# Graph network with gated updates on one core: the two residual rows summed ahead on GpSimd, the output stored group by group, two unused strips ahead of two tiles

## What was changed

A strip of 192 bytes is allocated ahead of `parts`, and one of 64 bytes between `parts` and `wide`; nothing reads or writes them. The rows of x1 and h2 are loaded group by group after the first gate of layer 0, into tiles that the MLP has left, and GpSimd sums them there. In the last layer the transposes of groups 0, 1 and 2 go behind the gates of chunks 2, 3 and 4, that of group 3 behind the last aggregation and ahead of the gate of chunk 5, and groups 4 to 6 stay behind the gate of chunk 6. VectorE adds the summed rows in one operation a group, and SyncE stores each group after it.

```diff
+    h2, x1_rows, spare_tile, second_rows = kept or (None,) * 4
+    if not one_by_one:
+        sb("parts_lead", [P, 48], F32)
     parts = None if one_by_one else sb("parts", [P, T, 2, P], F32R)
+    if not one_by_one:
+        sb("wide_lead", [P, 16], F32)
     wide = sb("wide", [P, RING, FIVE, W], F32R)
...
 def layer_pe(pe, l, begun, more, output):
...
             agg_pe(pe, l, c)
             if c < S - 1:
                 gate_pe(pe, l, c - 1)
+            if not more and c >= 3:
+                output(pe, range(c - 3, c - 2))
         if more:
             m_groups_pe(pe, l + 1, range(0, 2))
         gate_pe(pe, l, S - 2)
         if more:
             m_groups_pe(pe, l + 1, range(2, early - 1))
-        else:
-            output(pe, range(0, 2))
         gate_pe(pe, l, S - 1)
         if more:
             m_groups_pe(pe, l + 1, range(early - 1, early))
         else:
-            output(pe, range(2, G))
+            output(pe, range(S - 3, G))
...
 def layer_other(engine, l, begun, more, widen, sums, cell, messages, output):
...
             if c < S - 1:
                 cell(engine, l, c - 1)
+                if output and c >= 3:
+                    output(engine, range(c - 3, c - 2))
         if more:
             messages(engine, l + 1, range(0, 2))
         cell(engine, l, S - 2)
         if more:
             messages(engine, l + 1, range(2, early - 1))
         elif output:
-            output(engine, range(0, 2))
+            output(engine, range(S - 4, S - 3))
         cell(engine, l, S - 1)
...
         elif output:
-            output(engine, range(2, G))
+            output(engine, range(S - 3, G))
...
+    def sum_rows(g):
+        if g < 6:
+            return (x1_rows if g < 3 else h2)[:, g % 3, :, :]
+        return spare_tile[:, 0, 0:P].rearrange("p (j f) -> p j f", f=P)
+
+    def staged(g):
+        return second_rows[:, g % 2, :].rearrange("p (j f) -> p j f", f=P)
+
+    def rows_again_sp(sp):
+
+        sp.wait_ge(g_ready, 1)
+        for s, n in rows_stored:
+            sp.wait_ge(s, n)
+        for g in range(G):
+            if g >= 2:
+                sp.wait_ge(both_summed, g - 1)
+            for to, dram in ((sum_rows(g), x1_dram), (staged(g), h2_dram)):
+                for n, a, k in spans(g):
+                    sp.dma_start(to[0:n, 0:k, :], dram[P * a:P * a + n * k, :].rearrange("(t p) f -> p t f", p=n)
+                                 ).then_inc(rows_again[g % 2], 16)
+
+    def rows_out_sp(sp):
+        for g in range(G):
+            sp.wait_ge(out_rows, g + 1)
+            for n, a, k in spans(g):
+                sp.dma_start(out[P * a:P * a + n * k, :].rearrange("(t p) f -> p t f", p=n), sum_rows(g)[0:n, 0:k, :]
+                             ).then_inc(stored, 16)
+        sp.wait_ge(stored, 16 * G)
+
+    def rows_sum_pool(pool):
+        for g in range(G):
+            pool.wait_ge(rows_again[g % 2], 32 * (g // 2 + 1))
+            for n, a, k in spans(g):
+                nc.gpsimd.tensor_tensor(sum_rows(g)[0:n, 0:k, :], sum_rows(g)[0:n, 0:k, :], staged(g)[0:n, 0:k, :], ALU.add
+                                        ).then_inc(both_summed, 1)
+
+    def rows_out_pe(pe, groups):
+        for g in groups:
+            pe.wait_ge(x_new, S * pl.L + chunk_of(g))
+            if g >= 2:
+                pe.wait_ge(out_rows, g - 1)
+            for t in tiles(g):
+                mm = nc.tensor.transpose(mP[g % 2][:, (t - 4 * g) * P:(t - 4 * g + 1) * P],
+                                         xT[:, t * P:(t + 1) * P], w["ident"][:, :])
+            mm.then_inc(turned, 1)
+
+    def rows_out_dve(dve, groups):
+        dve.wait_ge(both_summed, G)
+        for g in groups:
+            dve.wait_ge(turned, g + 1)
+            for n, a, k in spans(g):
+                nc.vector.tensor_tensor(sum_rows(g)[0:n, 0:k, :], mP[g % 2][0:n, 0:k * P].rearrange(
+                    "p (t f) -> p t f", f=P), sum_rows(g)[0:n, 0:k, :], ALU.add).then_inc(out_rows, 1)
+
     def layers_sp(sp):
...
+            folds_sp(sp, 0, 1)
+            rows_again_sp(sp)
+            folds_sp(sp, 1, pl.L)
+            rows_out_sp(sp)
...
-            layers_other(dve, widen_dve, None, gate_dve, m_groups_dve, output_dve)
+            layers_other(dve, widen_dve, None, gate_dve, m_groups_dve, rows_out_dve)
```

More of the change, by code:

```diff
@@ L105, in gnn_kernel @@
         with ExitStack() as inner:
-            second, rows_stored, h2, folds = mlp(nc, pl, w, sems, xT, weight, x, h1_dram, run_dram, x1_dram, h2_dram, fold_dram,
+            second, rows_stored, kept, folds = mlp(nc, pl, w, sems, xT, weight, x, h1_dram, run_dram, x1_dram, h2_dram, fold_dram,
                                           shared, banks, inner, "", edge_sems)
@@ L112, in gnn_kernel @@
                 third, start = layers(nc, pl, w, sems, counts, xT, high, fold_dram, x1_dram, h2_dram, out,
-                                      rows_stored, shared, banks, innermost, "", None, edge_sems, h2)
+                                      rows_stored, shared, banks, innermost, "", None, edge_sems, kept)
             run_together(nc, first, second, start, third)
@@ L1517, in mlp @@
     rows_stored = [(rows_out[g % 3], 2 * total(g, 3)) for g in range(G - 3, G)]
-    return Stage([ahead_sp, mlp_sp], mlp_pool, mlp_act, mlp_pe, mlp_dve), rows_stored, h2, Folds(
+    return Stage([ahead_sp, mlp_sp], mlp_pool, mlp_act, mlp_pe, mlp_dve), rows_stored, (h2, xr, u_in, act1), Folds(
         fold_turned_pe, fold_turned_act, folded_pe, folded_act, folded)
@@ L1723, in layers @@
 def layers(nc, pl, w, sems, counts, xT, high, fold_dram, x1_dram, h2_dram, out, rows_stored, shared, banks, ctx, tag="",
-           one_by_one=None, edge_sems=None, h2=None):
+           one_by_one=None, edge_sems=None, kept=None):
     T, last, S, W, G = pl.tiles, pl.last, pl.steps, pl.width, pl.groups
@@ L2039, in layers_pe @@
             layer_pe(pe, l, False, True, None)
-        layer_pe(pe, pl.L - 1, False, False, output_pe)
+        layer_pe(pe, pl.L - 1, False, False, rows_out_pe)
     def layers_other(engine, widen, sums, cell, messages, output):
@@ L2133, in spans, with folds_sp @@
         return found + ([(last, full, 1)] if b > full else [])
-    def folds_sp(sp):
-        for l in range(pl.L):
+    def folds_sp(sp, first, end):
+        for l in range(first, end):
             if l:
@@ L2141, in output_sp @@
     def output_sp(sp):
-        if not one_by_one:
-            sp.wait_ge(wide_used, RING + five_of(pl.L, 0, 0))
         for s, n in rows_stored:
@@ L2191, in output_pool @@
             add_x1(nc.gpsimd, g).then_inc(summed, 1)
-    def layers_sp(sp):
-        folds_sp(sp)
-        output_sp(sp)
+    rows_again = [sem(f"rows_again{i}") for i in range(2)]
+    both_summed = sem("both_summed")
+    out_rows = sem("out_rows")
+    def sum_rows(g):
[4 more added lines that the diff above has]
+        return second_rows[:, g % 2, :].rearrange("p (j f) -> p j f", f=P)
@@ L2197, in layers_act, with layers_pool @@
+    def layers_sp(sp):
+        if one_by_one:
+            folds_sp(sp, 0, pl.L)
+            output_sp(sp)
+        else:
+            folds_sp(sp, 0, 1)
+            rows_again_sp(sp)
+            folds_sp(sp, 1, pl.L)
+            rows_out_sp(sp)
+    def layers_pool(pool):
+        if one_by_one:
+            output_pool(pool)
+        else:
+            rows_sum_pool(pool)
     def layers_act(act):
@@ L2207, in layers_dve @@
         else:
-            layers_other(dve, widen_dve, None, gate_dve, m_groups_dve, output_dve)
+            layers_other(dve, widen_dve, None, gate_dve, m_groups_dve, rows_out_dve)
     start = Start(pe_ahead, first_pe, first_dve, act_ahead, dve_ahead, first_act)
-    return Stage([layers_sp] if one_by_one else [twins_sp, layers_sp], output_pool, layers_act,
+    return Stage([layers_sp] if one_by_one else [twins_sp, layers_sp], layers_pool, layers_act,
                  general_pe if one_by_one else layers_pe, layers_dve), start
```

## What the kernel has to compute

```python
edge_index = jnp.stack([src, dst])
h = jnp.maximum(_layernorm(x), 0.0)
x = x + _L0_gnn_ref(h, edge_index, edge_weight, w1, b1, w2, b2, eps)      # x1
h = jnp.maximum(_layernorm(x), 0.0)                                       # first features of the layers, h2
x = x + _L1_gnn_ref(h, edge_index, weight, w_ih, w_hh, b_ih, b_hh)

def _L1_gnn_ref(node_embed, ...):
    x = node_embed
    for l in range(4):
        m = x @ weight[l]
        agg = segment_sum(m[src], dst)
        x = gru_cell(agg, x, w_ih, w_hh, b_ih, b_hh)
    return x + node_embed
```

## The kernel as it stood

| | |
|---|---|
| median of three executions | 1037.04 us (1035.6 to 1040.61) |
| profiled execution, its own time | 1037.78 us |
| its span | 1036.1 us |
| mean granted TensorE clock | 0.876 of full speed |
| busy: TensorE / VectorE / ScalarE / GpSimd | 756.4 / 705.4 / 665.2 / 430.2 us |
| the layers' matmuls of counts and parts (L1877) | 1372, 294.8 us busy |
| GpSimd's sums at the end (L2184) | 5, 6.9 us busy |

### One profiled run, no edit

The page is one execution under the profiler, slowest core; times in us unless marked ns, Lnnn a source line. Parts: engine busy times, 40 slices in busy tenths (PEclk is TensorE's granted clock), DMA queues, the critical chain, the costliest instruction groups (busy, mean ns, idle before and its releaser), DMA issues. The chain is left out here.

```text
span 1036.1 us, 14019 instructions
## 1 busy us (share of the span) xinstructions
PE 756.4 (73%) x3781; PEld 526.8 (51%) x3781; DVE 705.4 (68%) x1957; ACT 665.2 (64%) x1504; POOL 430.2 (42%) x448
## 2 busy tenths in 40 slices
PE   1254466556565656575657999999999999999992
PEld 1011134324343434343314777778776878688761
DVE  8899888879978987699897743365345444554423
ACT  5887666677657764867774885557565666566530
POOL 2777777777777777677777200000000000000002
PEclk9999877866876787679756999999999999999996
DMA  6653333333333333233334500000000000000024
GB/s 186 165 165 100 102 105 102 102 105 106 109 104 103 115 102 102 84 103 115 102 122 139 150 20 1 1 9 1 1 1 3 5 0 0 0 9 0 1 68 120
DMA packets 61743, 75.82 MB, mean 73 GB/s; under 512 B 11266, under 2 KB 39701, under 8 KB 61672
## 3 DMA queue, kind: packets, MB, share of 16 engines
q1 hardware_dynamic: 47944, 46.87, 14.2%
q0 software_dynamic: 13728, 28.14, 10.8%
HBM read 40.22 MB, written 34.58 MB: 72 GB/s over the span
## 5 line engine op out<-in xcount | busy, mean ns | idle before, releaser
L490 POOL DMA_INDIRECT rows<-h_rows,idx x400 | 388.0, 970 | 144.7 <-issue 106.9
L705 PE MATMUL bank<-hot_cnt,hot_src 128*128 128x500 bf16 x416 | 170.8, 506 | 223.3 <-DVE hot_cnt L1009 148.5
L1877 PE MATMUL bank<-wide,parts 128*128 128x448 f32 x1372 | 294.8, 373 | 0.9 <-ACT parts L1827 0.5
L1877 PEld LDWEIGHTS bank<-wide,parts 128*128 128x128 f32 x1372 | 256.6, 188 | 31.8 <-issue 7.4
L1851 ACT CAST wide<-counts 128x1344 fp32r<-128x1344 uint8 x140 | 182.4, 1314 | 50.3 <-PE bank L1877 45.5
L2184 POOL TENSOR_TENSOR counts<-counts 128x512 f32<-128x512 f32 x5 | 6.9, 1401 | 440.4 <-DMA counts<-x_rows 440.4
L705 PEld LDWEIGHTS bank<-hot_cnt,hot_src 128*128 128x128 bf16 x416 | 31.4, 106 | 310.7 <-issue 218.4
L1022 DVE SCALAR_TENSOR_TENSOR xs_run<-xs_run,now,rows 128x128 f32<-128x128 f32 x415 | 141.2, 340 | 53.7 <-ACT rows L620 52.2
L1032 DVE TENSOR_TENSOR counts<-bank,counts 128x500 f32 x208 | 140.3, 674 | 18.0 <-PE bank L705 13.4
L1009 DVE TENSOR_SCALAR hot_cnt<-iota_count,now 128x500 bf16<-128x500 f16 x416 | 147.4, 375 | 0.0
L598 ACT ACTIVATE hot_src<-iota_src,src_now 128x128 bf16<-128x128 bf16 x416 | 132.1, 388 | 23.5 <-PE bank L705 22.6
(11 more groups left out here) (211 smaller groups left out, 766.7 us busy)
## 6 DMA issues: line engine op xcount, KB each, us to landing
run_rows<-xs_run SPq DMA_DIRECT2D x104, 256.0 KB, 2.1
rows<-h_rows,idx POOLq DMA_INDIRECT x400
xs_run<-in_x_dram SPq DMA_DIRECT2D x6, 256.0 KB, 4.3
h_rows<-xs_run SPq DMA_DIRECT2D x6, 256.0 KB
shared<-h_rows SPq DMA_DIRECT2D x6, 256.0 KB, 4.8
xr<-in_x_dram SPq DMA_DIRECT2D x6, 256.0 KB, 4.1
xT<-h_rows SPq DMA_DIRECT2D x6, 256.0 KB
x_rows<-xr SPq DMA_DIRECT2D x6, 256.0 KB, 3.5
```

The source lines that it names most:

```text
L490: pool.indirect_dma_start(out=rows[:, b, j, :], out_offset=None, in_=h1_dram, in_offset=bass.IndirectOffsetOnAxis(ap=idx[:, b, j:j + 1], a ...
L705: mm = nc.tensor.matmul(countP[v][:, 0:TW], hot_src[:, u % 2, 2 * v + j, :], hot_cnt[:, 2 * v + j, :], start=(j == 0), stop=(j == 1))
L1877: mm = nc.tensor.matmul(aP[c % 2][:, 0:W], parts[:, t, k, :], wide[:, slot_of(c, j), t % FIVE, :], start=(t == 0 and k == 0), stop=(t == T ...
```

## A guess before measuring

TensorE was taken to bound the layers, x1's late loads and GpSimd's sums the end. End -5.7 us and transposes +1.8 us summed to -3.9 us, 1033.1 us; a slight lean for the strips gave 1032.5 us, range 1026 to 1037.

## On the chip

Faster: a run takes 1.1% less time than it did.

The changed kernel takes 1026.17 us (median; 1025.42 to 1028.96), against 1038.04 us for the kernel before on the same chip: 11.9 us less, ratio 0.9892, 95% interval 0.9873 to 0.9911. The profiled executions differ by less, 1036.1 against 1027.3 us of span. The edge stage and the MLP took longer in the second: the first matmul of the layers starts at 574.0 us there and at 571.4 us before.

The account below looks back on a forecast made before the run.

Parts of the forecast that it names:

- a lean of 0.6 us for the strips: Whole kernel: the forecast was set slightly below the summed 1033.1 us, at 1032.5 us, for the moved operands.
- The step that failed: the strips: Aggregation matmuls: the strips move both operands of all 1372; no row prices that, 5.7 us possible either way.
- 2% of their 284 us: Aggregation matmuls: size named for the unpriced operand move, 5.7 us either way, on 1372 times 207 ns.
- the 207 ns: Aggregations in the layers: 49 matmuls in 10.13 us without a gap, 207 ns each.
- The end: After the last update of the features: loads and GpSimd's sums leave, the last store goes at 1020.6, 5.7 us earlier.
- three additions: Behind VectorE's last update: two groups of 0.64 us, one of 0.28 us; 1.9 us with semaphores and transposes.
- The rest to the end of the span: After the last store leaves: 9.85 us to the end of the span, read from the kernel before.
- The transposes: Last layer: four groups now between aggregations or ahead of a gate, costing 4 times 0.44 us, 1.8 us.
- GpSimd's early sums: Sums of x1 and h2 taken early: they fall where neither engine is the bound; no cost counted.
- The rival that fell: Aggregations: the experiments' rival that the new output order brought the faster spacing and the strips do nothing; no chance given.
- the strongest case against the forecast: Aggregation matmuls: reading the moved tiles 4% slower, 11 us more, 1044 us; chance of a slower kernel 0.09.

## Looking back

### Why the prediction missed more than half of the gain

**The main cause.** The change is worth 11.9 us (ratio 0.9892, interval 0.9873 to 0.9911), and it is two gains of like size. The unused strips, added alone to the kernel before, took it from 1038.47 to 1031.93 us (ratio 0.9942, interval 0.9923 to 0.9961). The new output, without the strips, took it to 1033.74 us (ratio 0.9952, interval 0.9926 to 0.9978). The prediction had summed up the second alone, 3.9 us, and with a lean of 0.6 us for the strips forecast 1032.5 us.

**The step that failed: the strips.** The prediction said that no row prices a move of the operands of the 1372 aggregation matmuls, called 2% of their 284 us, 5.7 us, possible either way, and took some 0.6 us for it. They gave 6.2 us in the traces: the time between the first and the last weight load of an aggregation, added up over the 27 aggregations behind the first, is 270.6 us before and 264.4 us with the strips alone, both with the old output. TensorE bounds the four layers, so the whole of it reaches the end. That the size named came close is luck, as no row stood behind the 2%, and which side it would fall on was left to chance. The measured 1026.17 us lies at the lower edge of the stated range, 1026 to 1037 us. Of the 7.3 us by which the forecast gain fell short, about 5.6 us stand here and 0.9 us at the end (below); 1.0 us is the time before, 1037.04 us when the forecast was made and 1038.04 us with one execution more.

What makes the step to the fast spacing is the distance of the two tiles, and not the place of either. With 64 bytes more between the parts (loaded as weights) and the widened counts (streamed), an aggregation of 49 matmuls takes 9.81 us; with the old distance, at three of the four places tried for the pair, it takes 9.93 us or 10.12 us, and at the fourth (both moved by 192 bytes) nearly always 9.92 us. So at the old distance the place has a say in which slow value comes; at the new one two places were tried, and both are fast. The 64 bytes between the tiles are enough: with them alone, the parts unmoved, 9.80 to 9.82 us. Only this one other distance was tried, so the runs don't say which distances are good. A weight load itself took 188 ns (median) in every kernel, before and after; only the spacing changed.

The slow spacing needs neither a lower clock nor another engine. The granted clock was 1.00 from 940 to 1000 us before, with the strips alone and after. In the last 4.5 us of the last aggregation before (997.0 to 1001.5 us) VectorE, ScalarE, GpSimd and the DMA were idle, and the weight loads still stood 206 to 207 ns apart. Why the distance matters inside the chip isn't shown.

The Trainium skill, "TensorE: Matmul & The Clock Gate", section "Step-by-step: what each phase is for", says that TensorE reads the weights and the streamed operand over two independent ports, so that loading the next weights takes no bandwidth from the running matmul. By that alone one would expect no difference from the distance; the runs show 200 to 201 ns against 203 to 207 ns a matmul, and the measurement decides. Whether it is the two reads that meet is not shown.

**What the kernel before already showed.** Its chain of waits has both slow spacings in one layer:

```profile
933.66 9.93 PE bank L1877 x49
948.10 10.12 PE bank L1877 x49
```

The same 49 matmuls, with TensorE never idle between them and no wait in the chain, take two times that differ by 2%. So something other than the work set the spacing, and there could be time to win. The prediction divided a row of the slower kind by 49 and took the 207 ns as given.

**The end: the right path, undersized.** The prediction said that loads and GpSimd's sums would leave the end, that VectorE's last update would set it, and that the stretch behind it would shrink by 5.7 us. It shrank from 17.8 to 11.2 us, by 6.6 us. From the update to the end of the last issue it took 2.7 us, where 2.3 us were forecast as three additions, 0.3 us of semaphores and transposes, and the issue. On the chain stand instead four transposes of 1.13 us, at a granted clock of 0.55 from 1015.5 to 1018.5 us (0.44 us ahead of an aggregation, at 1.00), then two additions and the issue. The rest to the end of the span, carried over as 9.85 us, took 8.5 us. That is hardly chance: it is 8.4 to 8.6 us in all six profiles with the new output and 9.7 and 9.8 us in the two with the old one. DMA packets that start behind the last issue hold 0.52 MB before and 0.37 MB after; that this is the reason was not tested.

The kernel before also held its loads of x1 and h2 longer than their memory asked for. They waited not for the last widening of the counts, which ended at 988.81 us, but for the end of TensorE's last aggregation, at 1002.11 us: the first was issued at 1002.18 us. What an earlier wait alone would have gained was not run.

**The transposes: right.** Four groups in TensorE's way were put at 4 times 0.44 us, 1.8 us. From the start of the second aggregation of the last layer to the last update, the kernel with the strips alone takes 97.9 us and the whole change 99.7 us, 1.8 us more. That GpSimd's early sums cost nothing also held: the aggregations beside them took 9.81 us like all others.

**The rival that fell.** That the aggregations were faster because of the new order of work, and not of the strips, falls with the new output alone (9.93 and 10.12 us). That the moved operands would make the kernel slower, the strongest case against the forecast, falls with the strips alone.

**What stays open.** The layers began between 571.0 and 574.1 us in the eight profiles, one of each kernel: at 571.0 to 571.7 us before, with the new output alone, and with both tiles moved by 64 or 256 bytes, and at 572.9 to 574.1 us in the other four, which are the three with the new distance and the one with both tiles moved by 192 bytes. Whether that is chance or follows the strips was not tested. The medians speak against a cost of this size: the strips alone gained 6.5 us in time, where the aggregations alone account for 6.2 us.

### What to carry to other kernels

Where TensorE is never idle and the same sequence of matmuls takes two times in one trace, the spacing is worth an experiment: put a small unused strip between the tile of the weights and the streamed tile, then look at the spacing and not only at the total. Here 64 bytes did it; another kernel may need another distance, or gain nothing. A change that moves an operand, even by tiles that nothing reads, is part of the forecast, with a price or with a run of its own. Work that waits at the end for the memory of a stage can be taken ahead of it, if its cost is counted where it lands: here the end gave 6.6 us and the transposes took back 1.8 us. And look at what such a wait is for, as an earlier release may do part of it.

### What the hardware showed that was not expected

The spacing of loads and matmuls in a steady stream depended on 64 bytes of distance between the two operands: 200 to 201 ns with 25664 bytes, 203 to 207 ns with 25600 bytes, at the same granted clock of 1.00. With the old distance an aggregation ran at one of two medians, 203 or 207 ns, and at the first of them single spacings varied from 198 to 207 ns.

In the profile of the new output without the strips, the granted clock fell behind a wait of TensorE in the last layer (windows: stretch, its length, busy us of TensorE, weight loads, VectorE, ScalarE, GpSimd, then granted clock, DMA):

```profile
1003.00:1007.00 4.00, 4.00 (x16) 2.26 (x15) 0.00 (x0) 0.53 (x1) 0.00 (x0) 1.00 0.00 0
1007.00:1011.00 4.00, 1.81 (x6) 0.65 (x5) 1.31 (x2) 1.83 (x3) 0.00 (x0) 0.97 0.00 0
1011.00:1015.00 4.00, 4.00 (x8) 1.97 (x7) 2.48 (x4) 0.00 (x0) 0.00 (x0) 0.60 0.13 35
```

and its chain of waits shows the price in the gate products that follow:

```profile
1010.41 1.50 PE bank L1895 x2
1011.91 1.49 PE bank L1896 x2
1013.41 1.20 PE bank L1897 x2
1014.60 0.75 PE bank L1898 x2
```

The 0.60 is a mean over a stretch partly at 1.2 and partly at 2.4 GHz. The first three products took 4.2 us there; in the whole change the same three took 2.5 us at a clock of 1.00:

```profile
1006.68 0.99 PE bank L1899 x2
1007.67 0.75 PE bank L1900 x2
1008.42 0.75 PE bank L1901 x2
```

TensorE stood idle for 2.2 us ahead of them in both. Before the change it was 1.3 us, because two groups of transposes filled the wait. The other four profiles with the moved transposes have the same 2.2 us, and the three products took 2.5 us. So the fall was seen in one of six profiles; that the longer wait is behind it is not shown, and how often it happens was not measured.
